# A mixer's tensor and scalar work placed inside a sort, and its list work moved between stages, in a four-layer kernel

### Which function is being tuned?

```python
x = x + _L0_conv_ref(_ln_c(x), L0_conv_Wa, L0_conv_ba, L0_conv_Wb, L0_conv_bb, L0_conv_Wg, L0_conv_bg, L0_conv_Wo, L0_conv_bo)
t = _to_tokens(x)
t = t + _L0_ffn_ref(_ln_t(t), L0_ffn_router_w, L0_ffn_w1, L0_ffn_b1, L0_ffn_w2, L0_ffn_b2)
x = _from_tokens(t, x)
x = x + _L1_conv_ref(_ln_c(x), L1_conv_w, L1_conv_b)
t = _to_tokens(x)
t = t + _L1_ffn_ref(_ln_t(t), L1_ffn_W_gat, L1_ffn_att_src, L1_ffn_att_dst, L1_ffn_b_gat, L1_ffn_ln_gamma, L1_ffn_ln_beta, L1_ffn_W1, L1_ffn_b1, L1_ffn_W2, L1_ffn_b2, L1_ffn_edge_index)
```

### What does the change do?

**Start.** SP loads the edges ahead of `x`. VectorE makes `spread_out` and the signs first, after a wait for `c_ready`; TensorE's norm waits for `spread_out` only before its last part.

**Mixer 0 inside the sort.** TensorE and ScalarE go through mixer 0 between the norm and the first turn of the sort. ScalarE takes over the bias of `a` and the copies of `b`; the biases `bb` and `bo` become one more matmul of 512 columns with one contracted row in each group. VectorE keeps the gated products, eight of them ahead of steps 44 to 51 and eight ahead of 60 to 67 of the sort. Output, norm and router are cut into units -1 to 10, two in each of the rounds 12 to 17: VectorE's part stands at the steps of bit 6 and bit 2, that of TensorE and ScalarE ahead of the third turn of the round. The inversion of stage 0's norm moves to round 4, its scaling to round 5. The router's results move to PSUM bank 6.

**Lists.** `block_turn` is gone: POOL clears the image border at the end of stage 0 and fetches the 128 blocks one after the other behind the search. `ends_vector` moves from stage 1 to g = 10 of the convolution, the matmuls on its result to g = 11, `places_vector` to g = 13, the three list functions to the graph stage, between `s3_tok` and the wait for `prev_dst`; SP issues `prev_dst` behind the tables.

```diff
+PRODUCTS = (44, 60)
+ENDS_AT, STARTS_AT, PLACES_AT = 10, 11, 13
...
+        def router_at(st, E, h):
+
+            return bank[6][:, h * TPB * E:(h + 1) * TPB * E] if st == 1 else bank[4 + h][:, 0:TPB * E]
...
-                if s == 7 * NS and meanwhile is not None:
-                    meanwhile()
...
             pe.wait_ge(S("c_ready"), READY)
-            pe.wait_ge(S("spread_out"), 1)
...
+            pe.wait_ge(S("spread_out"), 1)
             for n in range(8):
                 ln_back(pe, 0, n)
...
+                    nc.tensor.matmul(bank[4 + g % 2][C:P, :].rearrange("p (i l) -> p i l", l=C), ones_f[0:1, 0:C], bb, start=True, stop=False)
                     for i in range(8):
-                        m = nc.tensor.matmul(bank[g % 2][C:P, i * C:(i + 1) * C], n_w[:, :, b, c0 + i], W[0, "Wb"], start=True, stop=True)
+                        m = nc.tensor.matmul(bank[4 + g % 2][C:P, i * C:(i + 1) * C], n_w[:, :, b, c0 + i], W[0, "Wb"], start=False, stop=(i == 7))
...
+        def l0_units(k):
+
+            if k == 12:
+                return (-1, 0)
+            return (2 * (k - 13) + 1, 2 * (k - 13) + 2)
+
+        def unit_tensor(pe, u):
+            if u + 1 < 8:
+                rows_out(pe, u + 1)
+            if u >= 0:
+                tail_tensor(pe, 1, u)
+
+        def unit_scalar(a, u):
+            if u >= 0:
+                tail_scalar(a, 1, u)
+
+        def unit_vector(v, u):
+            n = u + 1
+            if n < 8:
+                v.wait_ge(S("s0_out_t"), n + 1)
+                v.tensor_tensor(x_pair[:, group(n)], bank[5][:, :], x_pair[:, group(n)], ALU.add).then_inc(S("s0_out"), 1)
+            if u >= 0:
+                tail_vector(v, 1, u)
+            if u == 10:
+                v.sem_inc(done(0)[0], 1)
...
+                nc.scalar.activation(a_k[:, j * 512:(j + 1) * 512], bank[4 + (j + 2) % 4][C:P, :], ACT.Identity, bias=W[0, "ba"][C:P]).then_inc(S("s0_a"), 1)
...
+                nc.scalar.copy(b_h[:, c0:c0 + 8, :], bank[4 + g % 2][C:P, :].rearrange("p (i l) -> p i l", l=C)).then_inc(S("s0_b"), 1)
...
             pe.wait_ge(S("ends"), 1)
-            pe.wait_ge(S("y_ready"), at(1, "y_ready") + 8)
...
             v.sem_inc(S("s3_tok"), 1)
+            list_fields(v, link)
+            list_lasts(v, link)
+            list_joins(v, link)
             v.wait_ge(S("s3_prev_dst"), 16)
...
-            sp.wait_ge(S("s3_last_dst"), 1)
-            sp.dma_start(prev_dst[1:P, :], last_dst[0:P - 1, :]).then_inc(S("s3_prev_dst"), 16)
...
+            sp.wait_ge(S("s3_last_dst"), 1)
+            sp.dma_start(prev_dst[1:P, :], last_dst[0:P - 1, :]).then_inc(S("s3_prev_dst"), 16)
             sp.wait_ge(S("s3_tables"), 64)
...
+            g.wait_ge(*done(0))
+            image_zero(g, 2)
             g.wait_ge(S("sorted_out"), 16)
             g.wait_ge(S("block_found"), 1)
...
-                block_turn(g, n)
...
                 if kind == "half":
+                    if n % 4 == 0 and n:
+                        for u in l0_units(11 + n // 4):
+                            unit_tensor(pe, u)
                     pe.wait_ge(S("sort_half"), n + 1)
...
+                if kind == "step":
+                    taken += 1
+                    if (k, bit) == (4, 3):
+                        v.wait_ge(S("std"), 8)
+                        v.reciprocal(rstd0[:, :, :], rstd0[:, :, :]).then_inc(S("rstd"), 8)
+                    if (k, bit) in ((5, 4), (5, 1)):
+                        for n in range(4 if bit == 1 else 0, 8 if bit == 1 else 4):
+                            ln_scale(v, 0, n)
+                    for first, at_step in ((0, PRODUCTS[0]), (8, PRODUCTS[1])):
+                        if at_step <= taken < at_step + 8:
+                            l0_product(v, first + taken - at_step)
+                    if 12 <= k < 18 and bit in (6, 2):
+                        unit_vector(v, l0_units(k)[int(bit == 2)])
...
+            edges_sync(sp)
             sp.dma_start(x_pair[:, :], d["x"].rearrange("b c h w -> (b c) (h w)")).then_inc(S("x_in"), 16)
-            edges_sync(sp)
...
             l0_first(pe)
+            l0_tensor(pe)
             sort_tensor(pe)
+            pe.wait_ge(S("subs_read"), 8)
...
-                if g == 1:
+                if g == ENDS_AT:
+                    ends_vector(v, link)
+                if g == PLACES_AT:
                     places_vector(v, link)
```

More of the change, by code:

```diff
@@ L256, in program @@
             flip_i = flip[:, 2:3].bitcast(I32)
+        with region() as r:
+            below = sb("below", [P, 8, 2048], BF16, r)
         with region() as r:
@@ L501, in router_tensor @@
             for t in range(4 * g, 4 * g + 4):
-                m = nc.tensor.matmul(bank[4 + t // 16][:, (t % 16) * 2 * E:(t % 16 + 1) * 2 * E], n_pair[:, t * P:(t + 1) * P], W[st, "router"], start=True, stop=True)
+                m = nc.tensor.matmul(router_at(st, E, t // 16)[:, (t % 16) * 2 * E:(t % 16 + 1) * 2 * E], n_pair[:, t * P:(t + 1) * P], W[st, "router"], start=True, stop=True)
             if g % 4 == 3:
@@ new lines, in l0_scalar @@
+                nc.scalar.activation(g_l[:, j * 512:(j + 1) * 512], bank[4 + (j + 2) % 4][0:C, :], ACT.Sigmoid, bias=W[0, "bg"])
+                nc.scalar.activation(a_k[:, j * 512:(j + 1) * 512], bank[4 + (j + 2) % 4][C:P, :], ACT.Identity, bias=W[0, "ba"][C:P]).then_inc(S("s0_a"), 1)
+            for g in range(16):
+                c0 = (g % 8) * 8
+                a.wait_ge(S("s0_b_t"), g + 1)
+                if g >= 8:
+                    a.wait_ge(S("s0_ab_t"), g - 7)
+                nc.scalar.copy(b_h[:, c0:c0 + 8, :], bank[4 + g % 2][C:P, :].rearrange("p (i l) -> p i l", l=C)).then_inc(S("s0_b"), 1)
@@ L2190, in sort_scalar @@
             for n in range(2 * TURNS):
+                if n % 4 == 0 and n:
+                    for u in l0_units(11 + n // 4):
+                        unit_scalar(a, u)
                 a.wait_ge(S("sort_turned"), n + 1)
@@ L2212, in sort_vector @@
         def sort_vector(v, link):
+            v.wait_ge(S("c_ready"), READY)
+            link(v.tensor_copy(spread_out[:, :, :].rearrange("p t (b c) -> p t b c", b=2),
+                               ident[:, :].rearrange("p (t s) -> p t s", t=4)[:, :, 0:2].unsqueeze(3).broadcast_to([P, 4, 2, C])))
+            v.sem_inc(S("spread_out"), 1)
+            link(v.tensor_copy(flip_i, iota_p))
+            link(v.tensor_scalar(flip_i, flip_i, 1, None, ALU.bitwise_and))
+            link(v.tensor_scalar(flip[:, 0:1], flip_i, -2.0, 1.0, ALU.mult, ALU.add))
+            link(v.tensor_scalar(flip[:, 1:2], flip[:, 0:1], -1.0, None, ALU.mult))
             v.wait_ge(S("sort_edges"), 16)
@@ L2226, in sort_vector @@
             link(v.tensor_scalar(odd, odd, -1.0, None, ALU.mult))
-            v.wait_ge(S("c_ready"), READY)
-            link(v.tensor_copy(spread_out[:, :, :].rearrange("p t (b c) -> p t b c", b=2),
-                               ident[:, :].rearrange("p (t s) -> p t s", t=4)[:, :, 0:2].unsqueeze(3).broadcast_to([P, 4, 2, C])))
-            v.sem_inc(S("spread_out"), 1)
-            link(v.tensor_copy(flip_i, iota_p))
-            link(v.tensor_scalar(flip_i, flip_i, 1, None, ALU.bitwise_and))
-            link(v.tensor_scalar(flip[:, 0:1], flip_i, -2.0, 1.0, ALU.mult, ALU.add))
-            link(v.tensor_scalar(flip[:, 1:2], flip[:, 0:1], -1.0, None, ALU.mult))
-            now, after, halves, turns = [0, 0], [False, False], 0, 0
-            for kind, k, bit, h in sort_steps():
-                if kind == "step" and k == 8 and bit == 7:
-                    v.wait_ge(S("std"), 8)
-                    v.reciprocal(rstd0[:, :, :], rstd0[:, :, :]).then_inc(S("rstd"), 8)
-                if kind == "step" and k in (10, 11) and bit == k - 1:
-                    for n in range(4 * (k - 10), 4 * (k - 10) + 4):
-                        ln_scale(v, 0, n)
+            now, after, halves, turns, taken = [0, 0], [False, False], 0, 0, 0
+            for kind, k, bit, h in sort_steps():
+                if kind == "step":
[11 more added lines that the diff above has]
+                        unit_vector(v, l0_units(k)[int(bit == 2)])
                 if kind == "half":
@@ L2453, in _ @@
                 elif st in FFN:
[L2454 removed]
+                    ffn_vector(v, link, st)
                 if st == 2:
```

120 lines of the change are left out of this document (34 added, 86 removed).

### What did one profiled run look like?

The page is one execution under the profiler, slowest core; times in us unless marked ns, Lnnn a source line. Parts: engine busy times, 40 slices in busy tenths (PEclk is TensorE's granted clock), DMA queues, the critical chain, the costliest instruction groups (busy, mean ns, idle before and its releaser), DMA issues.

```text
span 2776.1 us, 20290 instructions
## 1 busy us (share of the span) xinstructions
PE 1389.2 (50%) x6502; PEld 642.8 (23%) x6502; DVE 1478.5 (53%) x2323; ACT 647.3 (23%) x1138; POOL 815.6 (29%) x870
## 2 busy tenths in 40 slices
PE   1022111798969750000000000248987999979889
PEld 0021111585224210000000000114444222224432
DVE  7999999635566404111111111587325655566566
ACT  1010000104621450010010100124014666630043
POOL 2000000255410578777777776700000000000000
PEclk8555555557979775555555555559988999989989
DMA  9920000000000841111111111301000000000000
GB/s 227 204 61 0 0 0 15 4 10 15 9 22 1 55 151 15 17 17 20 17 19 17 17 19 16 131 1 24 0 1 4 1 1 1 1 7 0 0 0 31
DMA packets 69686, 79.72 MB, mean 29 GB/s; under 512 B 43472, under 2 KB 61536, under 8 KB 67040
## 3 DMA queue, kind: packets, MB, share of 16 engines
q1 hardware_dynamic: 38976, 60.51, 10.0%
q0 software_dynamic: 26016, 9.69, 3.4%
q10 hardware_dynamic: 4608, 8.39, 0.9%
HBM read 30.03 MB, written 48.50 MB: 28 GB/s over the span
## 4 chain that ended last, share of the span: by engine, by line
PE 37%; DVE 27%; POOL 18%; issue 9%; DMA 2%; ACT 1%; POOLq 0%; DVEq 0%; ACTq 0%; SPq 0%
POOL rows L2007 13%; DVE keys L2277 11%; PE bank L1032 9%; PE bank L547 7%; PE bank L584 7%; PE bank L487 2%; PE bank L455 2%; POOL keys L2013 2%; POOL scratch_start L1987 2%; DMA rows<-scratch_row,idx_ring 2%; DVE x_pair L1542 2%; PE bank L569 2%; PE bank L1175 1%; PE bank L1184 1%; POOL rows L1995 1%
## 5 line engine op out<-in xcount | busy, mean ns | idle before, releaser
L2007 POOL DMA_INDIRECT rows<-scratch_row,idx_ring x512 | 501.8, 980 | 162.9 <-issue 158.3
L1603 PE MATMUL bank<-ident,last 128*20 128x128 f32 x3 | 0.8, 402 | 742.9 <-DVEq L1840 742.9
L2277 DVE TENSOR_TENSOR keys<-keys 128x1024 f32<-128x1024 f32 (+1 forms) x388 | 353.4, 952 | 7.5
L793 DVE TENSOR_TENSOR hid<-hid,bank 128x512 f32<-128x512 f32 (+1 forms) x256 | 232.2, 949 | 185.8 <-PE bank L569 184.6
L2141 POOL DMA_INDIRECT keys<-scratch_sorted,weights_odd x128 | 125.2, 978 | 605.0 <-DVEq L2330 499.7
L1799 DVE TENSOR_TENSOR z<-rows,a_dst_e 128x64 f32<-128x64 f32 x34 | 10.0, 293 | 508.1 <-DMA rows<-scratch_row,idx_ring 508.1
L648 ACT ACTIVATE hid<-bank,weights_odd 128x512 f32<-128x512 f32 x384 | 240.9, 684 | 153.1 <-PE bank L547 151.8
L547 PE MATMUL bank<-wide,weights_odd 64*128 64x512 f32 x768 | 227.7, 672 | 14.4 <-ACT hid L648 14.3
L584 PE MATMUL bank<-hid,weights_odd 128*64 128x512 f32 x768 | 208.6, 624 | 0.5 <-DVE hid L793 0.5
L1032 PE MATMUL bank<-wide,weights_even 128*128 128x512 f32 x416 | 186.8, 604 | 9.2 <-DVE x_pair L1097 8.4
L1603 PEld LDWEIGHTS bank<-ident,last 128*20 128x20 f32 x3 | 0.3, 108 | 743.8 <-issue 743.7
(11 more groups left out here) (432 smaller groups left out, 2380.7 us busy)
## 6 DMA issues: line engine op xcount, KB each, us to landing
scratch_sums<-wide SPq DMA_DIRECT2D x12, 2048.0 KB, 72.6
rows<-scratch_row,idx_ring POOLq DMA_INDIRECT x544, 2.4
scratch_y<-keys ACTq DMA_DIRECT2D x32, 256.0 KB, 2.4
scratch_sums<-sums_out SPq DMA_DIRECT2D x34, 192.0 KB, 1.9
y_low<-scratch_y SPq DMA_DIRECT2D x6, 1024.0 KB, 6.3
scratch_start<-wide SPq DMA_DIRECT2D x2, 2048.0 KB, 16.8
a_dst_e<-scratch_start SPq DMA_DIRECT2D x1, 4096.0 KB, 14.6
keys<-scratch_sorted,weights_odd POOLq DMA_INDIRECT x136, 2.7
```

The costliest lines, as they stand in the source:

```text
L793: v.tensor_tensor(blocks, blocks, bank[4 + b][:, :].unsqueeze(1).broadcast_to([P, KS, 512]), ALU.mult).then_inc(S("scaled"), 1)
L2007: g.indirect_dma_start(out=rows[:, b, c, :], out_offset=None, in_=row_d[:, :], in_offset=at(idx_ring[:, b, c:c + 1])).then_inc(s_gath[b], 16)
L2277: m = v.tensor_tensor(o, p, q, op)
```

### How long did it take before?

| what | us |
|---|---|
| median of 3 runs (lowest to highest) | 2785.37 (2777.03 to 2787.04) |
| the profiled execution | 2777.86 |
| its span, first to last instruction | 2776.1 |
| TensorE (PE), VectorE (DVE), ScalarE (ACT), GpSimd (POOL) busy in it | 1389.2, 1478.5, 647.3, 815.6 |
| the sort and its preparation, on VectorE | from 15.1 to 479.0 |
| the search | 479.1 to 514.6 |
| mixer 0 with norm and router of stage 1 | 514.7 to 659.2 |
| stage 1 from its first VectorE operation; convolution of stage 2 from its first matmul | 659.1; 810.4 |
| `s3_tok` | 922.7 |

### What was predicted before the run?

TensorE, then a chain between engines, bounds mixer 0 and VectorE the sort; neither needs the other's data. Terms 102 + 0 + 12 + 0 − 4 = 110 us off 2777.9 give 2668, adjusted towards the median to 2672; range 2640 to 2715.

### Did it help?

New time over old: 0.9575, so faster.

The changed kernel takes 2663.51 us (median of 4 runs, 2656.01 to 2670.26), the one before 2781.2 (median of 4): a ratio of 0.9575 with a 95% interval of [0.954, 0.961], 117.7 us less. The forecast was 2672, the range 2640 to 2715. The profiled execution took 2656.01 us.

A forecast was written before the change was run, and what follows sets the result against it.

The forecast's parts named there:

- Part 1: Mixer 0 into the sort: 144.4 us removed, 29.5 of VectorE work, breaks and 11 of stalls added; gain 102.
- the need of 11.6: Sort, second unit of a round: TensorE's 11.6 us plus 1, against 10.4 of cover, so 2 us late.
- Part 2: The start: packing stays held by POOL's memset until 15.9, so gain 0, or 6 us if not held.
- Part 3: Stage 1: `ends` leaves, removing TensorE's 8.16 us gap and half-pace groups; gain 12, from 8 to 13.
- Part 4: Convolution: `ends` costs 3, `places` 0, the lists' leaving gains 3; sum 0, bounds −10 and +10; fetches hidden.
- Part 5: Graph stage: list operations hold POOL (−3), the start table's load costs 1, late `prev_dst` costs 0; sum −4.
- So nothing is lost: Graph stage: first window at worst 12 us late, covered by 20 us of second-window gathers: 0, upper bound 12.
- A: Rival, all covered: higher sort clock, packing and POOL not held, convolution helped; gain 141, to 2641 us; chance 0.12.
- B: Rival, graph stage disturbed: late experts cost 12, POOL held at its bounds; 21 more, 2693 us; chance 0.15.
- D: Rival, units in the sort late throughout, 12 units two steps late each: 57 us, 2729 us; chance 0.05.
- C: Rival, slower: mixer work on TensorE becomes the sort's bound; up to 89 us slower, 2870 us; chance 0.04.
- the 121 us: Rival C's threshold: slower if over 121 of TensorE's 210 us of work stand exposed as VectorE idle in the sort.

The follow-up runs named there:

- second profile: The changed kernel run again as it is, on one chip with the four-repairs kernel: median of 6 runs 2658.27 us, 0.9564 of the kernel before.
- the pairs: Changed kernel with the first eight products taken two to a step, ahead of steps 44 to 47 of the sort: 2648.73 us in a single execution.
- The doubled `b`: Changed kernel with every group of `b` and its bias computed a second time, the result unchanged: 2716.35 us in a single execution.

### Why was the prediction right, point by point?

The main mechanism held: mixer 0 left the path, only VectorE's part of it came back into the sort, and the time lies inside the range. Term by term, to the last gather:

| part | forecast | measured | second profile |
|---|---|---|---|
| 1, mixer into the sort | 102 | 110.9 | 111.2 |
| 2, the start | 0 | 0.0 | 0.0 |
| 3, stage 1 | 12 | 9.9 | 14.5 |
| 4, convolution | 0 | 3.8 | 5.0 |
| 5, graph stage | −4 | −9.5 | −5.6 |
| sum | 110 | 115.1 | 125.1 |

That the sum of the first profile came within 5 us is in part luck: 9 and 4 us too little in parts 1 and 4 stand against 2 and 5.5 too much in parts 3 and 5. And two of the signs that the prediction named for being wrong did come: `prev_dst` ends a wait on the chain (part 5), and a later stage moved by over 5 us, which the second profile puts down to the clock.

**Part 1** is 9 us too small. VectorE's 29.5 us came as 25.9, and the 2 us of breaks that I added have the wrong sign: 40 more operations overlap their neighbours by up to 0.08 each, some 3 us, and no gap opened. The stalls came to 7.5 us instead of 11. I took the mean duration of an operation for what it costs in a stream. The stall of 6 at the ninth product was 6.1, and the pairs show its cause. The units stall for 1.4, not 5: ahead of a second unit VectorE also has the addition, and the variance and the root don't hold the scale, so the need of 11.6 stands against a cover of some 11 (by the prediction's prices); only rounds 14 and 15 wait, 0.7 us each.

**Part 2** is right, and its reason is shown: the memset held VectorE, and 6.3 us of gain lay behind it.

**Part 3** gave 9.9 of 12, and 14.5 in the second profile, above the 13 that I had called the most. The gap of 8.16 is gone; the rest hangs on the clock. From the first `hid` operation to the convolution the changed kernel took 118.2 us in one profile (TensorE's clock 0.92) and 113.5 in the other (0.97).

**Part 4**: the count cost 1.61 where I took 3; `places` cost 9.71 of idle time, where it was 8.37 at g = 1. These do not make the 3.8 gained: TensorE's idle time in the stretch rose from 19.7 to 21.5 us, its busy time fell from 92.7 to 87.1, at a mean clock of 0.89 instead of 0.85. So the gain goes with the clock, and what the lists' leaving gave by itself is not told apart. The fetches were hidden, with some 19 us to spare (13 in the second profile) instead of 15.

**Part 5** failed in two terms. POOL held by list operations, and the load: I took 4, and the two points that bound the scatter moved by 5.0 (5.2 in the second profile). "So nothing is lost", of the late first window, was wrong: 2.8 us more were lost in the first profile and 0.1 in the second. I had put ScalarE at most 12 us late against 20 us of POOL's gathers. Both numbers were off. The first window's wait for ScalarE, 2.0 in the kernel before, was 13.3 to 17.2 in the seven profiles with the late `prev_dst`, 11 to 15 us later, and the gathers covered 12 to 14 of it, because POOL was already in the second window's gathers when VectorE began to wait. ScalarE was later than the tables alone made it because the late experts met the load of the starts: the load was issued at 887.85 and took 14.1 us to land, and ScalarE's wait of 7.62 us for a store ended at 902.19, where the longest such wait before was 1.2. (Experts that start 1.6 us later behind `s3_tok` than before are enough to meet it: with the lists back in the convolution that wait was 10.7, but the first window still waited only 2.0.) Another 1.7 us went among the later windows (0.3 in the second profile); no row names their cause.

**The rivals.** A did not come: the sort's clock stayed at 0.52, packing was held. B has its mechanism in the profile, at 5.5 of its 21 us (1.6 in the second profile). D did not come. C did not come either. The doubled `b` shows the edge that part 1 named ("it just fits"): beyond 2 us more of TensorE's work ahead of the first product, nearly all of it counted; the 121 us are where the sign of the whole would turn, and no run went there.

### What carries over to other kernels?

When work of an idle engine is woven into the stream of a busy one, cost it by dates, not by busy shares: for every place where the busy engine takes a result, sum what the other must do between the last thing that freed it and that place. Take results in bursts where that frees the producer earlier, and cut a block of foreign work into pieces shorter than the buffers ahead of the next engine. A step that is moved off one path takes its neighbours along: the late `prev_dst` made the experts late, and late experts met a transfer that they used to miss. Cover that is nearly used up shows the loss in some executions only, here 0 to 3 us, so read more than one profile before such a term is called free or lost.

### What did the runs show that I had not expected?

- A copy of 0.43 us took 7.23 beside a memset on POOL, while the sort's first steps lost only 0.3 beside the same memset.
- POOL's scatters took 1.71 to 2.30 instead of 0.98 us beside VectorE's list operations, and 0.98 beside a reduction of 2.29.
- A transfer of 127 small pieces on a queue of its own landed 11 us after its issue, while another queue wrote the tables, and 1.7 us after it ahead of them.
- Two executions of one kernel differ by 6.6 us in the same 178 matmuls, at a mean granted clock of 0.80 and 0.65; the runs of one kernel spread over 22 us. A gain of 5 us shows between two points of a trace, if the clock between them is the same, and not in the total of one run: stage 1 alone took 136.8 or 141.4 us.
